# Spreading the values over state rows with 32-row products in a four-layer kernel, with all steps placed anew

**Trace summary.** One profiled execution on the slowest core, in us unless ns is written; L12 is line 12 of the kernel. 1 busy time (PEld: TensorE's weight loads), 2 busy tenths in 40 slices (PEclk: granted clock), 3 DMA queues, 4 the chain that ended last, 5 costly groups with the idle time before them and its releaser, 6 DMA issues.

```text
span 157.0 us, 3996 instructions; the slowest of 8 cores (155.6 to 157.0 us)
## 1 busy us (share of the span) xinstructions
PE 140.4 (89%) x1378; PEld 112.6 (72%) x1378; DVE 123.1 (78%) x460; ACT 76.9 (49%) x208; POOL 57.4 (37%) x87
## 2 busy tenths in 40 slices
PE   8898999999899999999966989998758799989962
PEld 6745876999687686878944679897446678867741
DVE  6167997994135976999777889999999878689981
ACT  3029979996113768757721543320214333366800
POOL 5031032130130749543344037996633122254000
PEclk9999999999999999999999999999999999999999
DMA  3679999994000000000000000000000000000001
GB/s 107 137 195 334 347 248 269 355 346 133 0 4 0 2 0 6 0 4 2 6 4 0 0 0 4 0 0 0 0 4 2 0 0 0 0 4 0 2 4 67
DMA packets 5351, 10.16 MB, mean 65 GB/s; under 512 B 1394, under 2 KB 3796, under 8 KB 4692
## 3 DMA queue, kind: packets, MB, share of 16 engines
q1 hardware_dynamic: 5332, 9.92, 20.8%
HBM read 9.65 MB, written 0.26 MB: 63 GB/s over the span
## 4 chain that ended last, share of the span: by engine, by line
PE 66%; DVE 19%; issue 5%; DMA 3%; ACT 3%; POOL 2%; SPq 0%; DVEq 0%; ACTq 0%; POOLq 0%
PE ring L474 12%; PE ring L516 12%; PE own L481 9%; PE ring L505 6%; PE own L549 4%; DVE early L1234 3%; PE ring L697 3%; DMA w_l<-in_wl 3%; PE own L530 3%; PE ring L725 3%; PE ring L586 2%; DVE EW L1114 2%; PE own L533 2%; PE ring L594 2%; DVE S L1024 2%
## 5 line engine op out<-in xcount | busy, mean ns | idle before, releaser
L1024 DVE CUSTOM_DVE_ANT_0 S<-ring,mb 128x128 f32<-128x128 f32 (+1 forms) x128 | 32.5, 319 | 7.8 <-PE ring L505 3.8
L516 PE MATMUL ring<-const_t,E 128*128 128x128 f32 x160 | 21.5, 275 | 0.6 <-ACT E L852 0.6
L974 POOL TENSOR_TENSOR S<-S,nmax 128x512 f32<-128x512 f32 x15 | 15.8, 1069 | 16.6 <-DVE nmax L1024 16.6
L516 PEld LDWEIGHTS ring<-const_t,E 128*128 128x128 f32 x160 | 17.9, 140 | 3.2 <-ACT E L852 0.8
L852 ACT ACTIVATE E<-S,nmax 128x256 f32<-128x256 f32 x32 | 15.8, 503 | 2.3 <-DVE nmax L1024 2.1
L869 ACT ACTIVATE ET<-ring 128x512 f32<-128x512 f32 x25 | 13.6, 594 | 4.8 <-PE ring L516 4.7
L847 ACT ACTIVATE E<-S 128x512 f32<-128x512 f32 x24 | 14.1, 628 | 2.7 <-DVE S L974 1.5
L1388 POOL TENSOR_TENSOR rs<-veps,minus_half 128x1 f32<-128x1 f32 x10 | 5.8, 576 | 23.2 <-DVE veps L1175 13.0
L1234 DVE TENSOR_TENSOR_SCAN early<-wP,early 128x516 f32<-128x516 f32 x8 | 12.1, 1533 | 0.3
L1046 DVE COPY ET<-ring 128x512 f32<-128x512 f32 x15 | 10.1, 685 | 2.0 <-PE ring L516 2.0
L981 POOL TENSOR_TENSOR early<-early,x1T 128x512 f32<-128x512 f32 x6 | 9.5, 1594 | 3.7 <-DVE early L1234 3.7
(11 more groups left out here) (209 smaller groups left out, 302.3 us busy)
## 6 DMA issues: line engine op xcount, KB each, us to landing
w_l<-in_wl SPq DMA_DIRECT2D x5, 1024.0 KB, 14.2
hT_in<-in_hin SPq DMA_DIRECT2D x2, 256.0 KB, 4.1
w_l<-in_wl SPq DMA_DIRECT2D x4, 128.0 KB, 4.3
w_l<-in_wl SPq DMA_DIRECT2D x2, 256.0 KB, 5.8
w_l<-in_wl SPq DMA_DIRECT2D x1, 512.0 KB, 12.1
rowt<-in_rows SPq DMA_DIRECT2D x1, 384.0 KB, 13.0
X_in<-in_x SPq DMA_DIRECT2D x2, 128.0 KB, 8.9
rowt<-in_rows SPq DMA_DIRECT2D x2, 128.0 KB, 8.2
```

The costliest lines, as they stand in the source:

```text
L516: ins = pe.transpose(bank("turn", layer, b, n)[:, k, :], e[:, k * P:(k + 1) * P], ident)
L974: engine.tensor_tensor(s, s, m, ALU.subtract).then_inc(done[ENGINE_OF["less", layer, b, n]], 1)
L1024: ins = dve.tensor_tensor_reduce(s[:, h * w:(h + 1) * w], ps[:, h * w:(h + 1) * w], bias, -1.0, HUGE, ALU.add, ALU.min, m[:, h:h + 1])
```

**Starting point.**

- time, median of 3 runs: 158.66 us (158.55 to 159.23)
- time of the profiled execution: 158.81 us
- its span on the slowest core (cores: 155.6 to 157.0): 157.0 us
- TensorE busy, matmuls: 140.4 us, 89%
- VectorE busy: 123.1 us, 78%
- ScalarE busy: 76.9 us, 49%
- GpSimd busy: 57.4 us, 37%
- granted TensorE clock, mean of each core: 0.994 to 1.0

**Task.**

```python
def layer2(x, state, ...):
    xa = layer_norm(x)
    sx = concatenate([state_row, xa[:, :-1]], 1) - xa
    m = einsum('blfd,fdc->blfc', tanh((xa + sx * maa_x) @ maa_w1), maa_w2)
    xw, xk, xv, xr, xg = (xa + sx * (maa_i + m_i) for each of the five)
    w = exp(-exp(time_decay + tanh(xw @ decay_w1) @ decay_w2))
    r, k, v, g = xr @ Wr.T, xk @ Wk.T, xv @ Wv.T, silu(xg @ Wg.T)
    def step(s, inp):                        # one token, state s of 8x8 per head
        k_l, v_l, w_l, r_l = inp
        a = k_l[..., :, None] * v_l[..., None, :]
        out = einsum('bhs,bhst->bht', r_l, faaaa * a + s)
        return a + w_l[..., None] * s, out
    y = group_norm(scan(step, s0, (k, v, w, r)))
    x = x + (y * g) @ Wo.T
    ...                                      # channel mixing
def layer3(x, audio_kv, ...):
    attn = softmax(where(mask, Q @ K.T * scale, -inf))
    return x + tanh(gate) * ((attn @ V) @ Wo.T)
```

**Change tried.** The spread is one TensorE step per stream instead of four. For each of four output positions it issues four products of 32 array rows, one for each quarter, into four different banks of the ring; each takes only the 32 rows that are nonzero for it. VectorE's multiplications of the quarters stay four steps. In the last layer `inv3` and `attn3` become one step in two halves of 128 channels, each with its own count, and `o3` starts with the first half; `o3` takes a bank of the ring instead of the stream's own. All four lists of steps are placed anew: steps change places, and some change engines (of the `z` steps VectorE has now three and GpSimd five, before it was two and six; the two `xw`, the two `xv` and `xr.A` are now on GpSimd, `xr.B` and `xaT` on VectorE, `ruk.A` on VectorE). At the end, `o3.B` now stands ahead of `o3.A` on both engines.

```diff
 PE_ORDER = """
...
-mix.B k2.A vp1.A vp0.A r2.A vp2.A d1.B v2.B vp3.A d2.B k2.B vp3.B r2.B vp2.B bonus.A vp0.B vp1.B plus.A bonus.B g2.A
-gather1.A gather0.A gather3.A gather2.A yT.A fill11 plus.B fill2 gather0.B gather2.B gather3.B gather1.B mg.B yT.B
...
-fr.B fv.B k3.B x4T.B q3.B turn3.A1 turn3.A0 scores3.B0 v3.B turn3.A3 turn3.A2 weigh3.A1 weigh3.A3 turn3.B1 turn3.B0
-turn3.B3 turn3.B2 weigh3.B1 weigh3.B3 o3.A o3.B
...
+d2.A k2.A vp.A d1.B v2.B r2.A d2.B k2.B fill8 bonus.A vp.B r2.B plus.A fill11 gather1.A bonus.B fill3 gather0.A
+gather3.A gather2.A yT.A g2.A plus.B gather1.B gather2.B gather3.B gather0.B mg.B yT.B fill9 ynT.A aT.A o2.A g2.B v3.A
...
+turn3.A1 scores3.B0 v3.B turn3.A2 turn3.A3 weigh3.A1 weigh3.A3 turn3.B0 turn3.B1 turn3.B3 turn3.B2 weigh3.B1 weigh3.B3
+o3.B o3.A
...
 DVE_ORDER = """
...
-centre1.A copy1.B6 apply1.A stats2.A norm2.A eps2.A inv1.B attn1.B shift1.A o1.B stats1.B norm1.B eps1.B
-centre1.B apply1.B stats2.B norm2.B eps2.B mw.A bias3 apply2.B mv.A xw.A xv.A shift1.B xxx.B mk.A norm3.A xg.A xr.A
-eps3.A mw.B mk.B mv.B xv.B vp1.A vp0.A scan1.A scan0.A vp2.A scan2.A vp3.A scan3.A vp3.B z3.A scan3.B vp2.B bonus.A
-scan2.B vp1.B vp0.B bonus.B scan0.B scan1.B gsum.A gvar.A z1.B root0.A root1.A root2.A root3.A root4.A root5.A root6.A
...
+eps1.A apply1.A stats2.A norm2.A eps2.A inv1.B attn1.B xaT.A shift1.A o1.B stats1.B norm1.B eps1.B centre1.B apply1.B
+stats2.B norm2.B eps2.B eps3.A mw.A apply2.B mv.A xaT.B shift1.B xxx.B mk.A xg.A mw.B mv.B mk.B xr.B vp1.A vp0.A
+scan1.A scan0.A vp2.A vp3.A ruk.A z0.A scan2.A scan3.A vp3.B bonus.A scan3.B vp2.B vp0.B scan2.B vp1.B z2.B z3.B
+scan1.B scan0.B gsum.A bonus.B gvar.A root0.A root1.A root2.A root3.A root4.A root5.A root6.A root7.A root8.A yn.A
...
-less1.A7 less1.A6 less1.A4 less1.A5 xb1.B less1.B4 less1.B6 less1.B2 less1.B1 less1.B0 rs1.A rs2.A apply2.A xxx.A
-rs1.B rs2.B xk.A rs3.A xr.B xw.B xk.B z1.A ruk.A z2.A ruk.B z0.A z2.B z3.B z0.B xg.B rs4.A rs3.B rs4.B keys3_0.A
...
+xxx.A rs1.B rs2.B xw.A xv.A xr.A xk.A xw.B rs3.A xv.B xk.B z1.A z2.A ruk.B z3.A z1.B z0.B apply3.A xg.B rs4.A xr2.A
...
-OWN_BANK = ("o0", "nT", "m2", "x1T", "o1", "xaT", "t", "yT", "ynT", "o2", "xcT", "fv", "x4T", "o3")
+OWN_BANK = ("o0", "nT", "m2", "x1T", "o1", "xaT", "t", "yT", "ynT", "o2", "xcT", "fv", "x4T")
...
+    if step[0] == "vp":
+        return [(f"vp{r}", step[1]) for r in range(4)]
...
-                elif name[0:2] == "vp":
+                elif name == "vp":
 
                     pe.wait_ge(*end("v2", b))
                     pe.wait_ge(*end("spread"))
-                    r = int(name[2])
                     for ct in range(CT):
                         for a in range(2):
-                            ins = pe.matmul(bank(name, b)[:, 2 * ct + a, :], spread[:, r, a, :], vT[b][:, ct, :],
-                                            start=True, stop=True)
+                            for r in range(4):
+                                rows_ = slice(32 * r, 32 * r + 32)
+                                ins = pe.matmul(bank(f"vp{r}", b)[:, 2 * ct + a, :], spread[rows_, r, a, :],
+                                                vT[b][rows_, ct, :], start=True, stop=True)
                     finish(ins)
...
                 elif name == "o3":
-                    pe.wait_ge(*end("attn3", b))
-                    token_major("o3", b, attnT[b], W3["o"])
+                    for k in range(CT):
+                        pe.wait_ge(*part("DVE", ("attn3", b), 2 * k + 2))
+                        ins = pe.matmul(flat("o3", b), attnT[b][:, k, :], W3["o"][:, k, :], start=(k == 0), stop=(k == CT - 1))
+                    finish(ins)
...
-                elif name in ("attn0", "attn1", "attn3"):
+                elif name == "attn3":
+
+                    dve.wait_ge(*all_weighed(3, b))
+                    for ct in range(CT):
+                        dve.reciprocal(sumT[b][:, ct, :], psS[b][:, ct, :]).then_inc(done["DVE"], 1)
+                        dve.wait_ge(*part("DVE", step, 2 * ct + 1))
+                        dve.tensor_tensor(attnT[b][:, ct, :], psO[b][:, ct, :], sumT[b][:, ct, :],
+                                          ALU.mult).then_inc(done["DVE"], 1)
+                elif name in ("attn0", "attn1"):
...
-                    dve.wait_ge(*made(name, b))
+                    dve.wait_ge(*made("vp", b))
```

More of the change, by code:

```diff
@@ L79 @@
 PE_ORDER = """
[L80 to L84, removed]
@@ L85 @@
-turn1.A5 weigh1.A1 weigh1.A2 turn1.A7 v1.B scores1.B0 weigh1.A5 weigh1.A6 weigh1.A3 weigh1.A4 weigh1.A7 turn1.B5
-turn1.B4 turn1.B7 turn1.B6 weigh1.B5 weigh1.B4 o1.A turn1.B2 turn1.B1 turn1.B0 turn1.B3 weigh1.B7 weigh1.B2 weigh1.B1
-weigh1.B6 weigh1.B0 weigh1.B3 xaT.A fill1 o1.B fill5 fill0 t.A mix.A mg.A fill4 fill8 fill6 xaT.B d1.A v2.A t.B d2.A
-mix.B k2.A vp1.A vp0.A r2.A vp2.A d1.B v2.B vp3.A d2.B k2.B vp3.B r2.B vp2.B bonus.A vp0.B vp1.B plus.A bonus.B g2.A
-gather1.A gather0.A gather3.A gather2.A yT.A fill11 plus.B fill2 gather0.B gather2.B gather3.B gather1.B mg.B yT.B
@@ L90 @@
-aT.A ynT.A v3.A o2.A g2.B ynT.B xcT.A k3.A o2.B fk.A fr.A fv.A xcT.B fill9 fill3 x4T.A fill7 aT.B q3.A fk.B scores3.A0
-fr.B fv.B k3.B x4T.B q3.B turn3.A1 turn3.A0 scores3.B0 v3.B turn3.A3 turn3.A2 weigh3.A1 weigh3.A3 turn3.B1 turn3.B0
-turn3.B3 turn3.B2 weigh3.B1 weigh3.B3 o3.A o3.B
+warm fill12 fill13 q0_0.A fill15 fill14 k0_0.A cast scores0.A0 q0_1.A k0_1.A turn0.A0 q0_1.B scores0.A1 k0_0.B k0_1.B
+turn0.A1 v0.A turn0.A2 turn0.A3 turn0.A4 scores0.B1 weigh0.A1 weigh0.A3 turn0.A5 q0_0.B turn0.A7 turn0.A6 sum0.A
@@ new lines @@
+weigh0.A5 scores0.B0 weigh0.A7 turn0.B4 turn0.B5 o0.A turn0.B6 v0.B turn0.B7 turn0.B0 nT.A turn0.B2 weigh0.B5 u0.A
+turn0.B1 turn0.B3 u1.A sum0.B weigh0.B7 weigh0.B1 weigh0.B3 m2.A k1.A o0.B x1T.A k1.B q1.A v1.A nT.B scores1.A0 u0.B
+u1.B scores1.A1 fill10 m2.B turn1.A0 x1T.B turn1.A2 q1.B turn1.A1 turn1.A3 scores1.B1 weigh1.A1 weigh1.A2 weigh1.A0
+turn1.A4 turn1.A6 turn1.A7 v1.B turn1.A5 scores1.B0 weigh1.A3 weigh1.A5 weigh1.A6 weigh1.A4 weigh1.A7 turn1.B5
+turn1.B4 turn1.B6 weigh1.B5 weigh1.B4 turn1.B7 o1.A turn1.B2 turn1.B0 turn1.B1 turn1.B3 weigh1.B7 weigh1.B0 weigh1.B6
@@ new lines @@
+weigh1.B1 weigh1.B3 weigh1.B2 fill6 xaT.A fill0 o1.B fill2 t.A mg.A mix.A fill1 fill5 fill4 xaT.B d1.A v2.A t.B mix.B
+d2.A k2.A vp.A d1.B v2.B r2.A d2.B k2.B fill8 bonus.A vp.B r2.B plus.A fill11 gather1.A bonus.B fill3 gather0.A
+gather3.A gather2.A yT.A g2.A plus.B gather1.B gather2.B gather3.B gather0.B mg.B yT.B fill9 ynT.A aT.A o2.A g2.B v3.A
+ynT.B xcT.A k3.A o2.B fk.A fr.A fv.A xcT.B x4T.A aT.B q3.A fk.B scores3.A0 fr.B fv.B k3.B fill7 x4T.B turn3.A0 q3.B
+turn3.A1 scores3.B0 v3.B turn3.A2 turn3.A3 weigh3.A1 weigh3.A3 turn3.B0 turn3.B1 turn3.B3 turn3.B2 weigh3.B1 weigh3.B3
@@ L93 @@
+o3.B o3.A
 """
 ACT_ORDER = """
[L96 to L104, removed]
+k0_0.A cast q0_1.A exps0.A0 k0_1.A exps0.A1 exps0.A3 q0_1.B exps0.A2 k0_0.B exps0.A4 exps0.A5 copy0.A2 exps0.A7
+exps0.A6 exps0.B4 copy0.A5 q0_0.B copy0.A7 exps0.B5 exps0.B6 table exps0.B7 exps0.B0 copy0.B4 exps0.B2 copy0.B6 nT.A
@@ new lines @@
+exps0.B1 exps0.B3 u0.A u1.A sum0.B k1.A x1T.A k1.B q1.A u0.B u1.B exps1.A2 exps1.A3 exps1.A0 exps1.A1 x1T.B copy1.A0
+q1.B exps1.A4 copy1.A3 exps1.A6 exps1.A5 exps1.A7 copy1.A4 copy1.A6 copy1.A7 exps1.B4 copy1.A5 exps1.B5 exps1.B6
+exps1.B7 copy1.B5 copy1.B4 copy1.B6 exps1.B0 exps1.B2 gate_tanh copy1.B7 exps1.B1 exps1.B3 copy1.B0 copy1.B3 copy1.B1
+copy1.B2 t.A mg.A d1.A v2.A mr.A t.B mr.B d2.A decay.A k2.A v2.B r2.A d1.B d2.B decay.B k2.B r2.B y.A sq.A g2.A y.B
+mg.B sq.B ynT.A aT.A g2.B x3.A xcT.A fk.A square.A fr.A xcT.B x4T.A aT.B fr.B exps3.A0 x4T.B k3.B exps3.A1 copy3.A0
@@ L105 @@
+q3.B copy3.A1 exps3.A2 exps3.A3 copy3.A2 copy3.A3 exps3.B0 exps3.B1 exps3.B3 exps3.B2 copy3.B0 copy3.B3 copy3.B2
 """
 DVE_ORDER = """
[L108 to L111, removed]
@@ L112 @@
-mask1.A0 less1.A3 less1.A0 mask1.A6 mask1.A7 m2.B mask1.A4 mask1.A5 copy1.A3 copy1.A1 mask1.B4 mask1.B5 mask1.B6
-mask1.B7 less1.B5 v1.B less1.B7 mask1.B2 mask1.B1 mask1.B0 inv1.A attn1.A mask1.B3 less1.B3 o1.A stats1.A norm1.A
-eps1.A centre1.A copy1.B6 apply1.A stats2.A norm2.A eps2.A inv1.B attn1.B shift1.A o1.B stats1.B norm1.B eps1.B
-centre1.B apply1.B stats2.B norm2.B eps2.B mw.A bias3 apply2.B mv.A xw.A xv.A shift1.B xxx.B mk.A norm3.A xg.A xr.A
-eps3.A mw.B mk.B mv.B xv.B vp1.A vp0.A scan1.A scan0.A vp2.A scan2.A vp3.A scan3.A vp3.B z3.A scan3.B vp2.B bonus.A
@@ L122 @@
-attn3.B o3.A o3.B
+blank zeros0 head_bias flags0 q0_0.A bias0 mask0.A0 mask0.A2 mask0.A1 mask0.A3 copy0.A0 mask0.A5 mask0.A4 mask0.A7
+mask0.A6 k0_1.B copy0.A1 v0.A copy0.A3 copy0.A4 mask0.B4 mask0.B5 inv0.A mask0.B6 ew0.A mask0.B7 sum0.A copy0.A6
+mask0.B0 attn0.A mask0.B1 mask0.B2 o0.A copy0.B5 ssq.A mask0.B3 apply0.A v0.B copy0.B7 stats3.B stats3.A copy0.B0
+inv0.B copy0.B2 ew0.B copy0.B3 copy0.B1 attn0.B m2.A o0.B ssq.B apply0.B v1.A nT.B mask1.A3 mask1.A2 mask1.A1 mask1.A0
```

(20 more changed lines are left out.)

**Outcome.** Change in run time: +2.6%.

The changed kernel took 162.69 us (median of 4 runs, 162.12 to 163.29) against 158.72 us before: ratio 1.0257, 95% interval 1.0226 to 1.0288. It was forecast at 158.3 us. Its profiled execution took 163.29 us with a span of 161.5 us.

The account below looks back on a forecast made before the run. The prediction took VectorE alone to bound the recurrent layer. It summed +1.0 us (z step), -1.6 us (scans) and +0.3 us (end) to -0.3 us, so 158.3 us, range 156.8 to 159.8 us.

Parts of the forecast that it names:

- one more z step: Recurrent layer, VectorE: it takes one z step more than before, counted as +1.0 us (1.02 us).
- scans that escape GpSimd: Recurrent layer: four VectorE scans no longer beside a GpSimd z step take 1.19 instead of 1.59 us, -1.6 us.
- the end: Last projections: the early start from the split against o3.A waiting behind o3.B, net +0.3 us.
- TensorE's relief: Recurrent layer: spread products of both streams fall from 7.8 to 2.9 us on TensorE, but this is not the gain.
- What VectorE itself gets decides: Recurrent layer: VectorE alone sets this stage, so the steps it gains or loses decide the time, not the faster spread.
- The exchange of mixing steps: Mixing steps VectorE hands to GpSimd against those it receives (ruk.A, xr.B, xaT): counted as even.
- A's projection behind B's: At the end, o3.A stands behind o3.B although its data are there earlier: adds about 0.85 us.
- the early start: At the end, the split lets half of the projection's 1.13 us start early: about -0.55 us.
- the reciprocal in two halves: At the end, the reciprocal split into two halves was taken to stay near 1.76 us.
- The way to slower that the prediction named: Scans stay slowed by GpSimd, leaving the added z step and the end's 0.3 us unpaid: 160.0 us; slower had chance 0.25.

**Why the prediction was wrong.**

The prediction was 158.3 us, 156.8 to 159.8. It summed up the recurrent layer (+1.0 us for one more z step, -1.6 us for scans that escape GpSimd) and the end (+0.3 us). The change took 162.69 us against 158.72 us.

**The main cause lies in the lists of steps, outside the recurrent layer.** Three edits to the changed kernel's lists bring the time back. With the table step alone put back to the front of ScalarE's list it took 161.23 us in median, where the kernel before took 158.66 us. With A's last projection also put ahead of B's the median was 160.40 us, and the three of eleven executions in which no core's clock fell took 158.22 to 158.59 us, the time of before. With three dummy products of TensorE more it took 158.81 us in median of twelve, none with a fall, against 158.32 us before in the same set (ratio 1.0023, interval 1.0007 to 1.0038). The spread by 32-row products and the division in halves stood in that last kernel unchanged: in this order of steps they didn't make the loss, and together with all else that moved they bring no gain.

**Step that failed: what the prediction left out of its sum.** It counted no time for steps outside the recurrent layer and the end, although the diff moved them too.

- The table load. The `table` step went from the first place of ScalarE's list to the middle. Its load then stood with the first operation that needs a table, behind the wait for TensorE's product, and its 1.28 us delayed the keys on every core (load at 9.26 us, conversion at 10.55 us). Before, it ran at 0.72 us, when ScalarE had nothing to do.
- TensorE's granted clock. The sum took it as full throughout, as the profile of before shows it. After the change it fell to half (1.2 GHz), for 3.4 us each (once for 6.8 us), near 12 to 13 us on four of eight cores and near 86 to 88 us on six. On the core with both falls the steps lay 3.0 us behind those of a core without: 0.7 us from ahead of the falls, 0.6 us by the first and 1.6 us by the second. Since the slowest core counts, this is paid whenever one core falls. The falls near 86 us went with three dummy products put into two idle stretches ahead of them, one of which was 1.10 us and became 0.23 us. The kernel with the three ran on another chip, and whether that had a part in it wasn't tested. For the first fall only the order in time is shown: on all four cores that fell TensorE had waited 1.66 us for the delayed keys right before, but a fifth waited as long and didn't fall; with the load at the start the profiled execution had no such fall.

**TensorE's relief is no gain, since VectorE sets the recurrent layer: right.** Four quarters took 1.17 us instead of about 3.6 to 3.9 us. With the spread alone changed in the kernel before, VectorE's steps from the first product with the keys to the sixth of eight scans, 13 us of work, moved by 0.16 us at most. That kernel took 162.65 us, though, so the relief had a price. TensorE's idle stretch where the last spreads used to run grew from 0.63 to 3.00 us, and on seven of eight cores the clock fell to half, for 6.8 us, within 0.4 us of its end. And four banks of six taken at once made a later product of the ring wait for VectorE, so that it was done 2.9 us later. With nine dummy products in place of the spreads the first fall was gone, but the wait stayed, a fall came behind it, and the kernel still took 162.02 us. The prediction named neither. In the full change other steps follow the spread in the ring, and that product was done at 109.46 us instead of 111.69 us.

**What VectorE itself gets decides: right in kind, but the scans' mechanism was wrong, and the terms mis-sized.** The scans were counted with -1.6 us, as four that escape GpSimd, by its having less to do. All eight became shorter, 2.5 us together, 1.22 us in mean instead of 1.53 us, though five of the eight still ran with GpSimd beside them for 0.57 to 1.27 us. A scan was lengthened only when it began in the middle of a GpSimd operation, by nearly what was left of it (0.83 us left: 1.92 us instead of 1.2 us); before, five scans began with 0.27 us or more left, after the change none did, with steps moved on both engines. The 0.4 us that the prediction put down to a z step of GpSimd beside the scan came from another operation, with 0.50 us left; that z step began 0.46 us after the scan. That the sign came out right is luck, as the shares of work that the sum went by don't set it. The added z step, counted with 1.0 us, made VectorE's z steps 0.6 us longer in sum on core 1 (three in 2.3 us instead of two in 1.7 us). From the first product with the keys to the sixth scan the stretch became 1.3 us shorter on a core with full clock (from 1.65 to 0.36 us behind the kernel before). It was given away around it: 0.65 us ahead of that first product, as VectorE mixed until 97.06 us with a step that had come from GpSimd and the spread of all four quarters ended only at 97.07 us, and 0.9 us at a mixing step behind the recurrent layer (xk2.A), where VectorE's two operations took 1.52 us instead of 0.61 us beside a step that had moved to GpSimd (xr2.A). The exchange of mixing steps, counted as even, wasn't.

**The end: right in direction, mis-sized.** Forecast +0.3 us, measured 0.7 us on the core with full clock (from 1.13 to 1.82 us behind the kernel before). A's projection behind B's adds 0.87 us, as estimated (0.85); the early start saved 0.43 us, not 0.55, and the reciprocal in two halves takes 0.95 us twice instead of 1.76 us once, with 0.25 us more for the division. So with A ahead again the two halves gain about 0.2 us, by these figures.

**The way to slower that the prediction named** (scans that stay slowed, 160.0 us) didn't happen; the change was slower for other reasons.

**What to carry to other kernels.**

When a diff moves all steps, look first at those without inputs: a warm-up operation that loads a table, and dummy products that hold TensorE's clock. They show no cost in the profile as long as they are in place; here each of the two cost over 1 us when it wasn't. When work is taken from an engine that isn't the limit, ask what its idle time and the buffers it takes at once do to the rest: here the idle time cost clock, and four banks at once a wait. When VectorE and GpSimd work side by side, look at which operation begins first, and not only at how much work each has.

**What was not expected of the hardware.**

- The clock fell on single cores of eight that run the same program: with the three dummies missing, 8 of 11 executions had one to three cores with a lower mean, while the others kept it at 0.993 or more. In the profiled one the core fell at 86.3 us.
- Three dummy products of about 0.43 us each, put into idle stretches, brought the median from 1.7 us to 0.5 us above that of the kernel before (160.40 against 158.66 us, then, on another chip, 158.81 against 158.32 us).
- A scan on VectorE was not lengthened by a GpSimd operation that began after it (1.20 to 1.23 us with up to 1.15 us of it beside the scan), but by one that was under way when it began: with 0.27, 0.50, 0.55, 0.83 and 1.04 us of it left, the scan took 1.36, 1.59, 1.63, 1.92 and 2.13 us.
- VectorE's scalar_tensor_tensor on 128x128 elements took 0.345 us with GpSimd at rest and up to 0.80 us beside GpSimd's two operations of `xr2.A`, which began within 0.05 us behind them.
